# Two buffers for A, and the last expert's inner columns in two halves

## The diff under test

`A_h` and `A_l` get two buffers, used in turn by expert. ScalarE's copy into `A_h` of expert e now waits for the down product of expert e - 2, no longer for that of e - 1. For the last expert (`LAST` = 7) up is made in two halves of 128 inner columns, the second half into the U bank of the other parity; `hidden`, `A_h` and `A_l` are made in the same two halves. Its down product takes the half as the outer loop and the tile of tokens as the inner one, and goes into a G bank and the router's bank instead of the two Y banks, so it no longer waits for `added`.

```diff
-        A_h, A_l = m.sb("A_h", [P, IT, OWN], F32R), m.sb("A_l", [P, IT, OWN], F32R)
+        A_h, A_l = ([m.sb(f"{x}{i}", [P, IT, OWN], F32R) for i in range(2)] for x in ("A_h", "A_l"))
...
+        LAST = E - 1
+        Y_last = G_bank[1 - LAST % 2], L_bank
+
+        def parts_of(e):
+
+            return [bass.ts(x, OWN) for x in range(IT)] if e == LAST else [slice(0, IT * OWN)]
...
                     for x in range(IT):
-                        c = bass.ts(x, P)
+                        c, to = bass.ts(x, P), bank[b]
+                        if e == LAST and done is u_done and x:
+
+                            pe.wait_ge(acted, LAST)
+                            to = bank[1 - b]
                         for d in range(DT):
-                            mm = product(pe, bank[b][:, bass.ts(x, OWN)], (W_h[:, d, n, c], W_l[:, d, n, c]), (X_h[:, d], X_l[:, d]), d == 0, d == DT - 1)
+                            mm = product(pe, to[:, bass.ts(x, OWN)], (W_h[:, d, n, c], W_l[:, d, n, c]), (X_h[:, d], X_l[:, d]), d == 0, d == DT - 1)
+                        if e == LAST and done is u_done and x < IT - 1:
+                            mm.then_inc(done, 1)
                     mm.then_inc(done, 1)
...
+            def down_by_halves():
+
+                _, Wd_h, Wd_l = ew.Wd[LAST % NW]
+                pe.wait_ge(ew.down_lo, LAST + 1)
+                for x in range(IT):
+                    pe.wait_ge(a_lo, LAST + x + 1)
+                    for t in range(T):
+                        w = bass.ts(t, P)
+                        mm = product(pe, Y_last[t][:], (A_h[LAST % 2][:, x, w], A_l[LAST % 2][:, x, w]), (Wd_h[:, x], Wd_l[:, x]), x == 0, x == IT - 1)
+                        if x == IT - 1:
+                            mm.then_inc(y_done, 1)
+
             pe.wait_ge(x_lo, T)
-            for e in range(E + 1):
-                if e < E:
-                    gate_up(e)
+            for e in range(E):
+                gate_up(e)
                 if e == 0:
                     route()
                 if e >= 1:
                     down(e - 1)
+            pe.wait_ge(gated, LAST)
+            pe.wait_ge(grown, 1)
+            down_by_halves()
...
-                act.wait_ge(acted, e + 1)
-                act.wait_ge(y_done, T * e)
-                act.copy(A_h[:].rearrange("p i n -> p (i n)"), hidden[:]).then_inc(a_hi, 1)
+                for i, part in enumerate(parts_of(e)):
+                    act.wait_ge(acted, e + i + 1)
+                    if i == 0:
+                        act.wait_ge(y_done, T * max(e - 1, 0))
+                    act.copy(A_h[e % 2][:].rearrange("p i n -> p (i n)")[:, part], hidden[:, part]).then_inc(a_hi, 1)
...
                 if e < E:
-                    dve.wait_ge(u_done, e + 1)
                     dve.wait_ge(gated, e + 1)
                     dve.wait_ge(a_lo, e)
-                    dve.tensor_tensor(hidden[:], U_bank[e % 2][:], gate[:], ALU.mult).then_inc(acted, 1)
-                    dve.wait_ge(a_hi, e + 1)
-                    dve.tensor_tensor(A_l[:].rearrange("p i n -> p (i n)"), hidden[:], A_h[:].rearrange("p i n -> p (i n)").bitcast(F32), ALU.subtract)\
-                       .then_inc(a_lo, 1)
+                    flat = lambda x: x[:].rearrange("p i n -> p (i n)")
+                    for i, part in enumerate(parts_of(e)):
+                        dve.wait_ge(u_done, e + i + 1)
+                        dve.tensor_tensor(hidden[:, part], U_bank[(e + i) % 2][:, part], gate[:, part], ALU.mult).then_inc(acted, 1)
+                        dve.wait_ge(a_hi, e + i + 1)
+                        dve.tensor_tensor(flat(A_l[e % 2])[:, part], hidden[:, part], flat(A_h[e % 2])[:, part].bitcast(F32), ALU.subtract).then_inc(a_lo, 1)
```

More of the change, by code:

```diff
@@ L1712, in down @@
                     for x in range(IT):
-                        mm = product(pe, Y_bank[t][:], (A_h[:, x, w], A_l[:, x, w]), (Wd_h[:, x], Wd_l[:, x]), x == 0, x == IT - 1)
+                        mm = product(pe, Y_bank[t][:], (A_h[e % 2][:, x, w], A_l[e % 2][:, x, w]), (Wd_h[:, x], Wd_l[:, x]), x == 0, x == IT - 1)
                     mm.then_inc(y_done, 1)
+            def down_by_halves():
[8 more added lines that the diff above has]
+                            mm.then_inc(y_done, 1)
             pe.wait_ge(x_lo, T)
-            for e in range(E + 1):
-                if e < E:
-                    gate_up(e)
+            for e in range(E):
+                gate_up(e)
                 if e == 0:
@@ L1797, in accumulate @@
                     dve.wait_ge(added, max(T * (e - 1) + t + 1, 0))
-                    dve.scalar_tensor_tensor(out=own.H[:, t], in0=Y_bank[t][:], scalar=comb[:, t, e:e + 1], in1=own.H[:, t], op0=ALU.mult, op1=ALU.add)\
+                    y = Y_last if e == LAST else Y_bank
+                    dve.scalar_tensor_tensor(out=own.H[:, t], in0=y[t][:], scalar=comb[:, t, e:e + 1], in1=own.H[:, t], op0=ALU.mult, op1=ALU.add)\
                        .then_inc(added, 1)
```

## The computation

```python
combine = jnp.zeros((T, E), jnp.float32).at[jnp.arange(T)[:, None], topi].set(aff)
gate = jnp.einsum('td,edi->tei', t, wg)
up = jnp.einsum('td,edi->tei', t, wu)
act = jax.nn.silu(gate) * up
moe = jnp.einsum('te,tei,eid->td', combine.astype(t.dtype), act, wd)
return x1 + moe.reshape(B, S, D)
```

## Where the time went without the edit

| | before |
|---|---|
| device time, 3 runs | 462.87 us (median), 462.1, 487.97 |
| the profiled execution's time | 459.93 us |
| its span on the slowest core (6) | 458.1 us |
| TensorE busy, whole span | 382.0 us (83%) |
| TensorE busy, 410 to 450 us | 39.61 of 40 us |
| TensorE busy, 450 to 458 us | 2.96 of 8 us |
| VectorE, ScalarE, POOL busy, whole span | 279.4, 233.8, 163.9 us |
| granted clock, 410 to 450 us | 1.00 |

### Profiler output for the unedited kernel

The page is one execution under the profiler, slowest core; times in us unless marked ns, Lnnn a source line. Parts: engine busy times, 40 slices in busy tenths (PEclk is TensorE's granted clock), DMA queues, the critical chain, the costliest instruction groups (busy, mean ns, idle before and its releaser), DMA issues. The chain is left out here.

```text
span 457.9 us, 7401 instructions; the slowest of 8 cores (452.0 to 458.1 us)
## 1 busy us (share of the span) xinstructions
PE 382.0 (83%) x2496; PEld 323.0 (71%) x2496; DVE 279.4 (61%) x670; ACT 233.8 (51%) x557; POOL 163.9 (36%) x130
## 2 busy tenths in 40 slices
PE   0799999885758698889899985877999959989995
PEld 0788888773547486667677774766788859879993
DVE  1565656645555768978684777796765446942433
ACT  1376776412637576776343343886654434444510
POOL 0265764101133334432210331334432101698740
PEclk9999999997959898999999999799999978999998
DMA  7910000004920003000120000891000059744001
GB/s 209 279 35 1 1 1 0 1 0 144 305 104 1 1 12 71 0 3 1 36 92 2 1 1 0 220 272 42 1 0 2 0 143 292 256 140 137 1 0 46
DMA packets 24773, 32.71 MB, mean 71 GB/s; under 512 B 4640, under 2 KB 15008, under 8 KB 24608
## 3 DMA queue, kind: packets, MB, share of 16 engines
q1 hardware_dynamic: 24208, 31.71, 23.0%
q10 hardware_dynamic: 528, 0.52, 0.6%
HBM read 31.71 MB, written 0.52 MB: 70 GB/s over the span
## 5 line engine op out<-in xcount | busy, mean ns | idle before, releaser
L785 DVE CUSTOM_DVE_ANT_0 at_Pr<-at_S_bank,all_mask 128x128 f32<-128x128 f32 (+3 forms) x64 | 30.7, 487 | 26.9 <-PE at_S_bank L627 26.9
L1417 POOL TENSOR_SCALAR ba_Pr<-ba_Pr,ba_rden 128x256 f32<-128x256 f32 (+1 forms) x32 | 25.3, 791 | 53.0 <-DVE ba_rden L1522 53.0
L959 POOL TENSOR_TENSOR bw_W_l<-bw_W_in,bw_W_h 128x1024 fp32r<-128x1024 f32 x12 | 28.5, 2374 | 42.2 <-DVE bw_W_h L955 42.2
L730 ACT ACTIVATE at_Pr<-at_Pr,at_least 128x128 f32<-128x128 f32 (+3 forms) x64 | 36.0, 563 | 9.0 <-DVE at_least L785 8.6
L170 POOL TENSOR_TENSOR tok_E_l<-all_H,tok_E_h 128x512 fp32r<-128x512 f32 x16 | 20.8, 1304 | 44.0 <-ACT tok_E_h L300 22.9
L1474 ACT ACTIVATE ba_Pr<-ba_Pr,ba_least 128x256 f32<-128x256 f32 (+1 forms) x32 | 19.7, 616 | 24.5 <-DVE ba_least L1512 24.3
L1609 POOL TENSOR_TENSOR ew_W_l<-ew_W_in,ew_W_h 128x2048 fp32r<-128x2048 f32 x6 | 27.7, 4614 | 8.6 <-ACT ew_W_h L1599 8.6
L633 PE MATMUL at_T_bank<-all_ident,at_Pr 128*128 128x128 f32 x160 | 29.2, 283 | 0.9 <-DVE at_PT L791 0.6
L1614 POOL TENSOR_TENSOR ew_Wd_l<-ew_Wd_in,ew_Wd_h 128x1024 fp32r<-128x1024 f32 x7 | 17.4, 2491 | 29.2 <-ACT ew_Wd_h L1604 29.2
L627 PE MATMUL at_S_bank<-at_K_s,at_Q_s 128*128 128x128 f32 (+3 forms) x64 | 24.6, 396 | 1.7 <-DVE at_least L785 1.6
L1512 DVE CUSTOM_DVE_ANT_0 ba_Pr<-ba_S_bank,sm_mask 128x256 f32<-128x256 f32 (+1 forms) x32 | 17.7, 553 | 11.1 <-PE ba_S_bank L75 10.9
(11 more groups left out here) (287 smaller groups left out, 1371.4 us busy)
## 6 DMA issues: line engine op xcount, KB each, us to landing
bw_W_in<-in_blk_w SPq DMA_DIRECT2D x6, 1024.0 KB, 14.7
bw_W_in<-in_blk_wo SPq DMA_DIRECT2D x8, 512.0 KB, 10.7
ew_W_in<-in_wg SPq DMA_DIRECT2D x8, 512.0 KB, 7.9
ew_W_in<-in_wu SPq DMA_DIRECT2D x8, 512.0 KB, 8.8
ew_Wd_in<-in_wd SPq DMA_DIRECT2D x8, 512.0 KB, 9.8
tok_W_in<-in_tok_w SPq DMA_DIRECT2D x1, 1536.0 KB, 15.3
aw_W_in<-in_attn_w SPq DMA_DIRECT2D x1, 1280.0 KB, 13.9
all_H<-in_pos SPq DMA_DIRECT2D x4, 256.0 KB, 8.4
```

Source lines behind the costliest of these rows:

```text
L730: act.activation(Pr[s % NP][:, 0:n], Pr[s % NP][:, 0:n], ACT.Exp, bias=least[:, one], scale=-1.0, accum_out=den[:, j % 2, h:h + 1])\
L785: dve.tensor_tensor_reduce(out=Pr[s % NP][:, 0:n], in0=S_bank[s % 2][:, 0:n], in1=mask[:, SEQ - n:SEQ], scale=-SCALE, scalar=-MASKED, op0= ...
L959: pool.tensor_tensor(self.piece(self.W_l, i), self.piece(self.W_in, i), self.piece(self.W_h, i).bitcast(F32), ALU.subtract).then_inc(self. ...
L1417: pool.tensor_scalar(Pr[w % NP][:, 0:n], Pr[w % NP][:, 0:n], rden[:, one], 1.0, ALU.mult, ALU.mult).then_inc(p_norm, 1)
```

## A guess before measuring

TensorE was taken to set the pace from 405 us to the tail; 462.9 us less a net gain of 2.2 gave 460.7, taken as 460.5 us, range 459.0 to 461.9.

## On the chip

The edit saved 0.69% of the run time.

| | before | after |
|---|---|---|
| device time, median of 21 runs | 460.85 us | 457.49 us |
| ratio after / before, 95% interval | | 0.9931 [0.9912, 0.9949] |
| the profiled execution's time | 459.93 us | 456.98 us |
| its span on the slowest core (6 in both) | 458.1 us | 454.9 us |
| TensorE busy, 410 to 450 us | 39.61 of 40 us | 40.00 of 40 us |

The change makes the kernel faster by 0.69%, which is 3.2 us of 460.85, with an interval of 2.3 to 4.1 us.

The account below looks back on a forecast made before the run.

Parts of the forecast that it names:

- TensorE sets the pace to the tail: From 405 us to the tail: TensorE runs the experts' products back to back, waiting only twice, 2.0 and 2.2 us.
- earlier experts gain nothing: Experts ahead of the last: no gain, as A is ready long before its down product.
- the last expert's copy waits only for the seventh down product to read A: Last expert: hidden begun at 446.89, copy at 449.70; with two A both halves should be there before 449.5.
- the other banks save the wait for the addition of the seventh expert's Y: Last down product: with other banks nothing waits for adding the seventh expert's Y; no separate size given.
- 2.4 us go between the two products: Before the last down product: TensorE's next product can start at 449.46 and not at 451.86, 2.4 us less.
- the additions and the second store would slip by 0.1 to 0.2 us: Tail: Ys come out 0.7 us apart, was 1.4, additions take 0.75 each; last addition and second store may slip.
- Net gain 2.2 us: Whole kernel: 2.4 us less before the last product, with a possible slip of 0.1 to 0.2 us at the end.
- the number of products stays: TensorE's last down product: the change leaves the number of products as it was; no size given.
- The time, 460.5 us with a range of 459.0 to 461.9: Device time: the sum gave 460.7 us, taken as 460.5 because one of three times before was lower, at 462.1.
- The way to a slower kernel: Earlier copies shift weight splitting, opening a second 2.0 us-like wait, clock 0.83: 1.7 us more, gain lost, 466.6 us; over 2% slower 0.01.

## Looking back

### Why the prediction was right about the pause and too high in its time

The main cause of the gain of 3.2 us is the pause of TensorE ahead of the last expert's down product, and it costs in two parts. The last product now starts 0.23 us behind the seventh's last matmul in place of 2.63, which gives 2.4 us on every core; with the last product 0.08 us shorter (2.49 for 2.57 us) the tail, which is the time from the seventh down product's last matmul to the end of the core's span, is 2.5 us shorter on a core whose last product ran at full clock. The rest, 0.7 us as a mean of the 8 cores, is what the last product lost at half clock (granted clock 0.50, matmuls 0.43 us apart in place of 0.23) on 8 of 16 cores of the two profiled executions of before and on none after. This split is read from the traces: the interval of the measured gain, 2.3 to 4.1 us, would hold the first part alone too. With the pause alone put back into the changed kernel it took 460.40 us beside 460.90 for before (ratio 0.9996), and 4 of 8 cores fell to half clock; with the pause of before filled by nine useless matmuls none fell, and the kernel took 459.89 us beside 461.21.

Point by point:

- That TensorE sets the pace to the tail, and that earlier experts gain nothing: right. The stretch ahead of the tail takes 69.30 us on core 6, and took 69.34. The other wait, 2.0 us for weights, is unchanged.
- That the last expert's copy waits only for the seventh down product to read A, so that a second buffer lets A be ready before it is wanted: right. Both halves are there 1.25 us before the last product starts.
- That the other banks save the wait for the addition of the seventh expert's Y: right, and small. With two buffers for A and the old banks the last product started 0.54 us behind the seventh's last matmul.
- That 2.4 us go between the two products: right, 2.63 us became 0.23.
- That the additions and the second store would slip by 0.1 to 0.2 us: wrong. The last addition starts 0.43 us behind the last matmul in both kernels, and from that matmul's start to the end of the span core 6 takes 3.6 to 3.7 us in both. The first tile's Y comes out 0.68 us ahead of the second, and an addition takes 0.68 us from start to start of the next, so they just fit.
- "Net gain 2.2 us": the term that was mis-sized. The pause was right and its price too low: the measured gain is 3.2 us [2.3, 4.1]. The prediction priced the pause on core 6, the slowest core, where the last product ran at full clock, and took that price for all cores. It counted the last product as unchanged ("the number of products stays"), so it put the lower clock behind the pause at nothing, where on 5 of 8 cores of the same trace that product took 3.53 to 4.18 us and not 2.58. The profile page of before, which is that of core 0 (span 457.9 us), shows it too: its row of the granted clock ends in 8, which is 0.8 to 0.9. By the tails in the traces 0.7 of the missing 1.0 us is this, 0.1 to 0.2 the slip that didn't come, and 0.1 the restart of TensorE.
- The time, 460.5 us with a range of 459.0 to 461.9: missed, at 457.49. Of the 3.0 us, 1.0 is the gain above, and 2.0 is the start of the sum: it took 462.9 us, the median of three runs, and over 21 runs the kernel before takes 460.85. The profiled execution had already stood at 459.93 us, and the runs in the ratio spread from 458.7 us to 462.9, so a range of 2.9 us around one of three values was too narrow. The start is the larger error: 460.85 less the predicted gain of 2.2 is 458.65 us, 1.2 us above the measured time.
- The way to a slower kernel, a new wait for weights with a drop of the clock behind it: it didn't come. Its mechanism, a wait with a lower clock behind it, was the right one in the wrong place: it was already at work in the tail of the kernel before. The 2.0 us wait for the fourth expert's weights that it started from is in both kernels, and so is the clock behind it: core 6 has 0.83 granted from 400 to 410 us before and after.

That a mean over the cores carries over to the device time, which is that of the slowest core, isn't shown by one row; in the first profile of before the slowest core was one at full clock (458.1 us) and the next one, at 457.9, had lost 1.2 us by half clock in its tail. The six kernels compared with before agree with it: the interval of each measured difference holds what the mean of its tails gives.

The halves of the last expert brought nothing: without them the kernel took 458.42 us, ratio 0.9935 to before, where the whole change has 0.9931. With two buffers for A and nothing else it has 0.9934; the other banks shorten the tail by 0.4 us more (6.81 to 6.39), less than the times can part. The second buffer alone accounts for 2.8 of the 3.2 us by which the tail became shorter.

### What to carry to other kernels

A short stall of TensorE ahead of its last products is worth more than its length if the clock falls behind it: look at the distance between matmuls behind the stall, on every core and not on the slowest alone, before pricing it. Where TensorE waits for a buffer that another engine can't write yet because TensorE still reads it, try a second buffer first, as here it gave nearly the whole gain; cut the work into halves only where the chain behind the wait can't be moved ahead of it. And when a time before comes from three runs, set it beside the profiled run's own time, and let the range hold both.

### What the runs showed of the hardware

After about 40 us without a break at full clock a pause of TensorE of 2.24 us (the kernel before, two executions) or 2.33 us (the changed kernel with the pause put back) was followed by a fall of the granted clock to half on 12 of 24 cores, beginning 0.4 to 1.5 us after work had started again, so not in the pause itself. A pause of 1.10 us was not followed by it on any of 8 cores, one of 0.15 us on none of 8, and where there was no pause it came on none of 16. What decides which cores it strikes is not shown. Nine matmuls whose result nobody reads, put into the 2.24 us, were followed by no fall on 8 of 8.

The same traces have more waits of TensorE like it, further ahead. In the eight profiled executions a wait for an expert's weights, at 396 to 409 us, lasted 1.9 to 2.0 us on 46 of 64 cores, and on 14 of them the clock fell to half 0.2 to 1.4 us after it. Shorter waits for weights, of 0.4 to 1.7 us, come 42 times behind 388 us, and none was followed by a fall within 3 us. Core 6 of the changed kernel is one of the 14 (us; busy time of PE, PEld, DVE, ACT, POOL; granted clock, DMA share, GB/s):

```profile
400.00:410.00 10.00, 8.01 (x44) 7.20 (x43) 4.48 (x5) 5.28 (x6) 10.00 (x3) 0.83 0.59 186
```

So the changed kernel still pays for a wait of this kind on the slowest core of its profile. What removing that one would give was not measured.

The Trainium skill, "TensorE: Matmul & The Clock Gate", section "HAM oscillation — how this bites in real kernels", tells of a kernel whose TensorE waits for DMA between groups of matmuls and restarts each at the low clock. The runs here agree that a fall to the low clock follows waits, at 2.24 us with a shorter wait than in that example, and for one on ScalarE and VectorE. They differ in that the matmuls here start again at the full clock and slow down only 0.4 to 1.5 us later.
